# Cross-attention and FFN kernel: the keys spread evenly, 375 to each quadrant, from step 3 on

## The chip, the cores and the metric

The kernel runs on one core of a Trainium2 chip. The metric is device time in microseconds (us) of one execution, lower is better. The engines are called PE (matrix multiplication, with PEld for its weight loads), DVE (vector engine), ACT (scalar engine), POOL and SP; SP only issues DMAs here. Line numbers such as L970 are those of the kernel before; where rows of the changed kernel are shown, their numbers are its own.

## What is computed

For 32 batch items with 56 query rows of 512 and 1500 context rows (keys) of 512, all float32:

```python
def _L0_xattn_ref(text, features, Wq, bq, Wk, bk):
    Q = jnp.einsum('btx,dx->btd', text, Wq) + bq
    K = jnp.einsum('bpx,dx->bpd', features, Wk) + bk
    scores = jnp.einsum('btd,bpd->btp', Q, K) * scale
    attn = jax.nn.softmax(scores, axis=-1)
    return jnp.einsum('btp,bpd->btd', attn, features)

x = x + _L0_xattn_ref(_layernorm(x), ctx_4096, Wq, bq, Wk, bk)
x = x + jnp.einsum('bsi,io->bso', _layernorm(x), sign) * softplus(scale)
```

## The kernel before

A step handles two batch items (b = 0, 1), so there are 16 steps, p = 0 to 15. Steps 0 to 2 are written out, steps 3 to 10 are four passes of a loop of two steps, steps 11 to 15 are written out again. The two weight matrices of the attention are multiplied once at the start (`wqk`), so in each step only the queries are multiplied by it, and the raw context rows serve as keys and as values.

**Keys.** The 1500 rows of an item are three thirds of 500 rows. Row 4q + k of a third stands on partition q, place k (k = 0 to 3), so a third takes 125 partitions; the load (`load_keys`, L317) takes 128, whose last three hold the first rows of the next third and are not used. There are two buffers `keys[par]`. The loads of step p + 2 are issued by SP as the attention of step p releases each third (L360), six loads of 1 MB.

**Turning.** For the scores the feature dimension must stand on the partitions. DVE transposes 32x32 blocks (`turn`, L569): turn j (0 to 15) takes 32 features of all keys of both items into slot j % 12 of `turned`. There a partition quadrant (32 partitions) i holds the keys that came from partitions 32i to 32i + 31, column by column: third g, place k, and c = 0 to 31 within the quadrant. Of quadrant 3 only c = 0 to 28 are keys (29 = `REST`, since 125 = 3 x 32 + 29).

**Scores** (`score`, L948 to L972). For each turn j, four quadrants times two items are eight matmuls, each with 32 rows of contraction and 56 queries, into PSUM bank i of `scores`, rows b x 64. Three quadrants take 384 columns, quadrant 3 takes 12 x 29 = 348. The float32 matmul is two instructions in the profile, so a turn has 16 and a step 256. The unused columns of quadrant 3 are set to -1e30 once (L764), so their exponentials are zero.

**Behind the scores**, PE computes queries for later steps (L908), the feed-forward part of the step before (L979 to L983), the transposes of the probabilities (`transpose_probs`, L929, of which two of the three groups go through PSUM banks of `scores`), and the attention (`attend`, L944). DVE takes the row maximum (L669) for the softmax, ACT the exponentials (L471) and the copies of the transposed probabilities (L481, a helper at L423). PE's order in a step is: scores(p), queries, feed-forward(p - 1), transposes(p), attention(p). DVE turns the keys of step p + 1 in step p: turns 0 and 1 behind the softmax bias, up to turn 10 during the attention, and turns 11 to 15 in step p + 1, between the pieces of the residual and layer norm of step p. The first of them waits until the keys of step p + 1 are there (L577).

**SP's order** in a step p: wait for `x1_ready` (attention p - 1 done and residual added), load `x_res`; wait for `result_ready`, store the output of step p - 1; load an `x_norm` for a later step when its buffer is free (in steps 1 and 2 an additional one stands ahead of the store); then the six key loads of step p + 2. SP issues strictly in this order, and a wait holds all that stands behind it.

Of the kernel before, what the change touches and what calls it, by code (L numbers as in the profile page):

```python
# [24 lines left out]
def xattn_ffn_kernel(nc, x, ctx_in, Wq, bq, Wk, bk, sign, scale, out):  # L25
# [12 lines left out]
    MAIN = Q // 16 * 16  # L38
    REST = Q - (QUADS - 1) * QUAD
    GAPS = QUAD - REST  # L40
    assert Q * KT_N == S and KPG == C and 96 < Q < 128 and T <= HALF and STEPS % 2 == 0 and 6 <= AHEAD <= SLOTS < J

    x_v = x.rearrange("(n b) t d -> n b t d", b=2)
    out_v = out.rearrange("(n b) t d -> n b t d", b=2)
# [2 lines left out]
    with ExitStack() as stack:  # L47
# [106 lines left out]
        keys_loaded = [sem(f"keys_loaded{i}") for i in range(2)]  # L154
# [151 lines left out]
        def _(sp):  # L306
            def load_keys(p, par, g, loaded=None):
                for b in range(2):
                    dst = keys[par][:, g, b, :, :].rearrange("q k d -> q (k d)")
                    at = p * (2 * S) + (b * S + g * GK)  # L310
                    if is_last(p) and b == 1 and g == GROUPS - 1:
                        src = ctx_rows[at:at + GK, :].rearrange("(q k) d -> q (k d)", k=KPG)
                        sp.dma_start(dst[0:MAIN], src[0:MAIN]).then_inc(keys_loaded[par], 16)
                        sp.dma_start(dst[MAIN:Q], src[MAIN:Q]).then_inc(keys_loaded[par], 16)
                    else:
                        src = ctx_rows[bass.ds(at, 128 * KPG), :].rearrange("(q k) d -> q (k d)", k=KPG)
                        sp.dma_start(dst, src).then_inc(loaded or keys_loaded[par], 16)  # L317

            def store(p):
                dst = out_v[bass.ds(p, 1)].rearrange("n b t d -> (n b) t d")  # L320
# [100 lines left out]
        def _(act):  # L421
# [54 lines left out]
            def probs_copy(p, g):  # L476
                bank = (bank_b[:, :], scores[:, 0, :], scores[:, 1, :])[g]
                act.wait_ge(probsT_full, p * GROUPS + g + 1)
                if is_first(p):
                    act.wait_ge(signs_split, C)  # L480
                copy(probsT[0:Q, KPG * g:KPG * (g + 1), :],  # L481
                     bank[0:Q, 0:KPG * R].rearrange("q (k r) -> q k r", r=R)).then_inc(probsT_copied, 1)

            def y_to_quadrants(p):
                act.wait_ge(x1n_turned_ready, p + 1)
# [76 lines left out]
        def _(dve):  # L562
# [227 lines left out]
            def step(p, par, half):  # L790
# [106 lines left out]
        def _(pe):  # L897
# [25 lines left out]
            def transpose_probs(p):  # L923
                for g in range(GROUPS):
                    bank = (bank_b[:, :], scores[:, 0, :], scores[:, 1, :])[g]

                    pe.wait_ge(exp_ready, p * GROUPS + (1 if g == 0 else GROUPS))
                    for k in range(KPG):
                        mm = pe.transpose(bank[0:Q, k * R:(k + 1) * R], probs[0:R, KPG * g + k, 0:Q], ident[0:R, 0:R])  # L929
                    mm.then_inc(probsT_full, 1)  # L930

            def attend(p, par):
                if is_first(p):
                    pe.wait_ge(crep_ready, 1)
                else:
                    pe.wait_ge(x1_ready, p)
                for g in range(GROUPS):
                    pe.wait_ge(probsT_copied, p * GROUPS + g + 1)
                    if g == GROUPS - 1 and not is_first(p):

                        pe.wait_ge(result_ready, p)
                    for k in range(KPG * g, KPG * (g + 1)):
                        for b in range(2):
                            mm = pe.matmul(attended[b * HALF:b * HALF + T, :], probsT[0:Q, k, b * HALF:b * HALF + T],  # L944
                                           keys[par][0:Q, g, b, k - KPG * g, :], start=(k == 0), stop=(k == KT_N - 1))
                    mm.then_inc(attended_group, 1)

            def score(p, par):  # L948
# [3 lines left out]
                    pe.wait_ge(q_spread_act, p * 10)  # L952
                if not is_first(p):
                    pe.wait_ge(exp_ready, p * GROUPS)
                for j in range(J):
                    if is_first(p):
                        pe.wait_ge(first_q_spread_act, 2 * j + 2)
                    if is_first(p) and j % QUADS == 0:
                        pe.wait_ge(first_q_spread_dve, 2 * (j // QUADS) + 2)
                    pe.wait_ge(turned_ready, p * J + j + 1)  # L960
                    for i in range(QUADS):
                        n = REST if i == QUADS - 1 else QUAD
                        rows = slice(QUAD * i, QUAD * (i + 1))
                        columns = scores[:, i, 0:KT_N * QUAD].rearrange("p (g k c) -> p g k c", g=GROUPS, c=QUAD)
                        for b in range(2):
                            if j % QUADS == i:
                                q = queries_of[rows, q_place(p, par), j // QUADS, b, :]
                            else:
                                q = qT[rows, (j - i) % QUADS - 1, j // QUADS, b, :]
                            mm = pe.matmul(columns[b * HALF:b * HALF + T, :, :, 0:n], q,  # L970
                                           turned[rows, j % SLOTS, :, b, :, 0:n], start=(j == 0), stop=(j == J - 1))
                    mm.then_inc(turned_used, 1)  # L972

            def feed_forward(p):
# [117 lines left out]
```

## Time and profile before

| | |
|---|---|
| time, median of 3 runs | 499.33 us (496.6 to 499.34) |
| the profiled execution's own time | 497.35 us |
| its span in the profile | 495.6 us |
| PE busy | 485.3 us (98%) |
| DVE busy | 387.4 us (78%) |
| ACT busy | 305.7 us (62%) |
| DMA | 233 GB/s mean |
| chain that ended last: PE | 84% (attention L944 32%, scores L970 31%, queries L908 9%) |
| the same chain: DMA 8%, DVE 3%, ACT 2% | |

The chain that ended last is followed back from the last instruction: at each step to what released it, or to the instruction before it on its engine. Times in the rows are microseconds from the start of the span. The granted TensorE clock is shown as 9 (90% of full speed or more) in every one of the page's 40 slices but the fourth, an 8.

### The profile page before, as it was taken

To read this page: it belongs to the slowest core of one execution; us is meant where nothing else is said; L and a number is where in the kernel's file an instruction comes from. 1 tells how busy PE (TensorE), PEld (TensorE's weight loads), DVE (VectorE), ACT (ScalarE), POOL (GpSimd) and SP (SyncE) were. 2 spreads that over 40 slices of the span, in tenths; PEclk is the share of its full clock that TensorE was granted. 3 is DMA by queue.
4 is the path that set the end of the run, shared out by engine and by line. 5 is a ranking of instruction groups with operands and counts; after the bars stand their busy time and mean duration, and the time that the engine had idled before them with its cause. 6 is when DMAs were issued, how large, how long until landed. Compare 5 with 4: busy or idle time off the path is not lost.

```text
span 495.6 us, 14047 instructions
## 1 busy us (share of the span) xinstructions
PE 485.3 (98%) x5680; PEld 278.3 (56%) x5680; DVE 387.4 (78%) x624; ACT 305.7 (62%) x801; POOL 31.9 (6%) x92
## 2 busy tenths in 40 slices
PE   8988999999999999999999999999999999999997
PEld 5656364583656646473655647364564747365545
DVE  2897979879887978787896978788698777778623
ACT  3293848747685766679496666768576636447420
POOL 1100001101101000000101000010100000000000
PEclk9998999999999999999999999999999999999999
DMA  8996774927659293856739293765919375680000
GB/s 277 396 395 263 263 304 145 407 71 284 264 182 385 52 421 116 329 213 230 333 113 425 63 385 144 300 261 184 382 27 414 127 306 224 233 314 20 21 19 19
DMA packets 22316, 115.35 MB, mean 233 GB/s; under 512 B 3481, under 2 KB 3705, under 8 KB 9993
## 3 DMA queue, kind: packets, MB, share of 16 engines
q1 hardware_dynamic: 21636, 114.52, 59.6%
q8 instruction: 28, 0.46, 0.4%
q10 hardware_dynamic: 642, 0.29, 0.2%
q14 instruction: 10, 0.08, 0.1%
HBM read 111.13 MB, written 3.67 MB: 232 GB/s over the span
## 4 chain that ended last, share of the span: by engine, by line
PE 84%; DMA 8%; DVE 3%; ACT 2%; SPq 1%; issue 1%; DVEq 0%
PE attended L944 32%; PE scores L970 31%; PE bank_c L908 9%; DMA keys<-in_ctx 4%; DMA x_norm<-in_x 4%; PE scores L929 3%; PE bank_a L979 2%; PE bank_a L980 2%; PE bank_a L983 2%; ACT probs L471 1%; PE bank_b L929 1%; DVE gmax L669 1%; SPq L317 1%; PE bank_b L908 1%; ACT qT L423 0%
## 5 line engine op out<-in xcount | busy, mean ns | idle before, releaser
L569 DVE STREAM_TRANSPOSE turned<-keys 128x768 f32<-128x768 f32 x244 | 219.1, 948 | 2.4
L970 PE MATMUL scores<-turned,qT 32*56 32x384 f32 (+1 forms) x3072 | 171.3, 477 | 1.6 <-issue 1.3
L944 PE MATMUL attended<-keys,probsT 125*56 125x512 f32 x768 | 168.3, 594 | 0.6 <-ACT probsT L423 0.6
L970 PE MATMUL scores<-turned,queries_of 32*56 32x384 f32 (+1 forms) x1024 | 159.8, 478 | 1.5 <-DVE turned L583 1.5
L970 PEld LDWEIGHTS scores<-turned,qT 32*56 32x56 f32 x3072 | 90.7, 124 | 51.2 <-issue 24.4
L423 ACT ACTIVATE probs<-probs 32x128 f32<-32x128 f32 (+1 forms) x240 | 72.1, 301 | 76.5 <-DVE probs L710 71.0
L944 PEld LDWEIGHTS attended<-keys,probsT 125*56 125x56 f32 x768 | 54.3, 130 | 102.3 <-issue 100.7
L423 ACT ACTIVATE qT<-queries_of 32x448 f32<-32x448 f32 (+2 forms) x182 | 95.6, 525 | 9.2 <-DVE queries_of L627 2.8
L970 PEld LDWEIGHTS scores<-turned,queries_of 32*56 32x56 f32 x1024 | 63.2, 124 | 27.7 <-issue 18.6
L471 ACT ACTIVATE probs<-scores,ebias 120x512 f32<-120x512 f32 x48 | 32.4, 685 | 47.3 <-DVE ebias L675 47.3
L423 ACT ACTIVATE xnT<-xn_turned 32x128 f32<-32x128 f32 (+1 forms) x192 | 56.3, 293 | 6.6 <-DVE xn_turned L617 2.1
L908 PE MATMUL bank_c<-xnT,wqk 128*128 128x224 f32 (+1 forms) x272 | 49.6, 339 | 0.6 <-ACT xnT L423 0.6
L908 PEld LDWEIGHTS bank_c<-xnT,wqk 128*128 128x128 f32 x272 | 45.0, 199 | 9.2 <-issue 8.3
L690 DVE SCALAR_TENSOR_TENSOR x<-attended,rinv,x_res 120x512 f32<-120x512 f32 x16 | 11.9, 746 | 42.9 <-PE attended L944 42.9
L669 DVE TENSOR_REDUCE gmax<-scores 120x4 f32<-120x1536 f32 x16 | 28.1, 1755 | 3.5 <-PE scores L970 3.5
L715 DVE TENSOR_TENSOR x1nT_low<-probs,x1nT_high 128x480 fp32r<-128x480 f32 x15 | 9.9, 659 | 25.9 <-ACT x1nT_high L423 25.9
L979 PE MATMUL bank_a<-signs_high,x1nT_high 128*120 128x512 f32 x60 | 25.8, 430 | 0.0
L398 POOL TENSOR_TENSOR yvar<-ymv,eps 120x1 f32<-120x1 f32 x16 | 3.0, 189 | 341.5 <-DVE ymv L698 341.5
L980 PE MATMUL bank_a<-signs_low,x1nT_high 128*120 128x512 f32 x60 | 23.6, 393 | 0.0
L929 PE MATMUL scores<-ident,probs 120*125 120x120 f32 x128 | 16.7, 273 | 0.6 <-ACT probs L471 0.6
L423 ACT ACTIVATE probsT<-bank_b 125x480 f32<-125x480 f32 x16 | 9.1, 571 | 12.4 <-PE bank_b L929 12.4
L423 ACT ACTIVATE probsT<-scores 125x480 f32<-125x480 f32 x32 | 16.5, 571 | 0.3 <-PE scores L929 0.3
(122 smaller groups left out, 347.3 us busy)
## 6 DMA issues: line engine op xcount, KB each, us to landing
keys<-in_ctx SPq DMA_DIRECT2D x95, 1024.0 KB, 8.3
x_res<-in_x SPq DMA_DIRECT2D x34, 112.0 KB
out<-x1n SPq DMA_DIRECT2D x30, 112.0 KB
x_norm<-in_x SPq DMA_DIRECT2D x28, 112.0 KB
keys<-in_ctx SPq DMA_DIRECT2D x1, 896.0 KB
keys<-in_L_xattn_Wk SPq DMA_DIRECT2D x1, 768.0 KB, 5.8
keys<-in_L_xattn_Wq SPq DMA_DIRECT2D x1, 768.0 KB, 7.9
probsT<-in_L_ffn_sign SPq DMA_DIRECT2D x2, 256.0 KB, 22.2
```

Source lines behind the costliest of these rows:

```text
L423: return nc.scalar.activation(out_ap, in_ap, ACT.Copy)
L471: nc.scalar.activation(probs[0:R, KPG * g:KPG * (g + 1), :].rearrange("r k (i c) -> r i k c", c=QUAD), scores[0:R, :, KPG * QUAD * g:KPG * ...
L569: nc.vector.transpose(turned[:, j % SLOTS, :, :, :, :].rearrange("p g b k c -> p (g b k) c"), keys[par][:, :, :, :, QUAD * j:QUAD * (j + 1 ...
L669: nc.vector.reduce_max(gmax[0:R, :], scores[0:R, :, 0:KT_N * QUAD], AX_X).then_inc(gmax_ready, 1)
L690: nc.vector.scalar_tensor_tensor(out=x1[0:R, :], in0=attended[0:R, :], scalar=rinv[0:R, :], in1=x_res[0:R, :], op0=ALU.mult, op1=ALU.add). ...
L908: mm = pe.matmul(bank[:, (yc - y0) * n * 2 * T:(yc - y0 + 1) * n * 2 * T], wqk[:, xc, yc * 128:(yc + 1) * 128], xnT[:, at:at + n, xc, :, : ...
L929: mm = pe.transpose(bank[0:Q, k * R:(k + 1) * R], probs[0:R, KPG * g + k, 0:Q], ident[0:R, 0:R])
L944: mm = pe.matmul(attended[b * HALF:b * HALF + T, :], probsT[0:Q, k, b * HALF:b * HALF + T], keys[par][0:Q, g, b, k - KPG * g, :], start=(k ...
L970: mm = pe.matmul(columns[b * HALF:b * HALF + T, :, :, 0:n], q, turned[rows, j % SLOTS, :, b, :, 0:n], start=(j == 0), stop=(j == J - 1))
L979: pe.matmul(bank_a[0:R, :], x1nT_high[:, c, :], signs_high[:, c, :], start=(c == 0), stop=False)
L980: pe.matmul(bank_a[0:R, :], x1nT_high[:, c, :], signs_low[:, c, :], start=False, stop=False)
L983: mm = pe.matmul(bank_a[0:R, :], x1nT_low[:, c, :], signs_high[:, c, :], start=False, stop=(c == C - 1))
```

## The change

From step 3 on, each quadrant gets 375 keys (125 of each third) in place of 384, 384, 384 and 348. Of quadrants 0 to 2 the last three c of place k = 3 (rows on partitions 29 to 31 of each quadrant) are no longer scored there. These nine rows of each third and item are loaded once more from the context, onto partitions 125 to 127, places k = 0 to 2, where before the first rows of the next third lay. The column count of a matmul is then 3 x 125 in every quadrant; the columns 125 to 127 of each third hold -1e30.

- `move_keys` on SP: for each third it waits until its two loads have landed (`keys_loaded` is now one semaphore for each buffer and third) and issues two copies, one for each item, of 3 partitions x 3 rows x 512. They count on `keys_moved`, six copies a step.
- In step p (2 to 14) SP moves the keys of step p + 1: third 0 at the start of the step, thirds 1 and 2 behind the load of `x_res` (in step 2 behind the additional `x_norm`).
- From step 3's keys on, the first turn waits for the six copies (`keys_moved`) in place of the loads.
- In step 2, once, DVE waits for the three copies of the transposed probabilities and sets the gap columns of all four banks (L874 of the changed kernel). PE's scores from step 3 on wait for it.
- The transposes of the probabilities take all 128 columns and stand 128 apart in PSUM, not 120, so that they leave the gap columns alone; their copies and the attention take 128 partitions, not 125.

```diff
+            def move_keys(p, par, half, g):
+                sp.wait_ge(keys_loaded[par][g], half * 32 + par * 32 + (16 if is_last(p) and g == GROUPS - 1 else 0))
+                for b in range(2):
+                    at = p * (2 * S) + b * S + g * GK
+                    rows = ctx_rows[bass.ds(at, GK), :].rearrange("(q k) d -> q k d", k=KPG)[REST:REST + GAPS * QUAD, KPG - 1, :]
+                    sp.dma_start(keys[par][Q:128, g, b, 0:GAPS, :],
+                                 rows.rearrange("(i m) d -> i m d", m=QUAD)[:, 0:GAPS, :]).then_inc(keys_moved[par], 16)
...
             def step(p, par, half):
+                nxt = (p + 1, 1 - par, half + par)
+                if not (is_one(p, 0, 1) or is_last(p)):
+                    move_keys(*nxt, 0)
                 if not is_first(p):
                     sp.wait_ge(x1_ready, p)
                     load_x(sp, p, x_res, x_res_loaded)
                 if is_one(p, 1, 2):
                     next_x(2 * p + 2)
+                if not (is_one(p, 0, 1) or is_last(p)):
+                    move_keys(*nxt, 1)
+                    move_keys(*nxt, 2)
...
-                    dve.wait_ge(keys_loaded[par], half * 96 + par * 96 + (16 if is_last(p) else 0))
+                    if is_early(p):
+                        for g in range(GROUPS):
+                            dve.wait_ge(keys_loaded[par][g], half * 32 + par * 32)
+                    else:
+                        dve.wait_ge(keys_moved[par], half * 96 + par * 96 - 96)
...
                 row_sums(p)
+                if is_one(p, LOOP - 1):
+                    dve.wait_ge(probsT_copied, (p + 1) * GROUPS)
+                    nc.vector.memset(
+                        scores[:, :, 0:KT_N * QUAD].rearrange("p i (g c) -> p i g c", g=GROUPS)[:, :, :, COLS:KPG * QUAD],
+                        LOW).then_inc(psum_set, 1)
...
-                        mm = pe.transpose(bank[0:Q, k * R:(k + 1) * R], probs[0:R, KPG * g + k, 0:Q], ident[0:R, 0:R])
+                        mm = pe.transpose(bank[:, k * 128:k * 128 + R], probs[0:R, KPG * g + k, :], ident[0:R, 0:R])
...
+                if not is_early(p):
+                    pe.wait_ge(psum_set, 2)
...
+                            columns = scores[b * HALF:b * HALF + T, i, 0:KT_N * QUAD]
+                            if not is_early(p):
+                                columns = columns.rearrange("p (g c) -> p g c", g=GROUPS)[:, :, 0:COLS]
+                                k_rows = turned[rows, j % SLOTS, :, b, :, :].rearrange("p g k c -> p g (k c)")[:, :, 0:COLS]
+                            else:
+                                n = REST if i == QUADS - 1 else QUAD
+                                columns = columns.rearrange("p (g k c) -> p g k c", g=GROUPS, c=QUAD)[:, :, :, 0:n]
+                                k_rows = turned[rows, j % SLOTS, :, b, :, 0:n]
+                            mm = pe.matmul(columns, q, k_rows, start=(j == 0), stop=(j == J - 1))
```

On SP, the written-out step 2 before, from its load of `x_res` (L303 is any load of x, L322 the store, L317 a key load):

```order
L303 DMA x_res<-in_x 56x512 x2
L303 DMA x_norm<-in_x 56x512 x2
L322 DMA out<-x1n 56x512 x2
L317 DMA keys<-in_ctx 128x2048 x4
L303 DMA x_norm<-in_x 56x512 x2
L317 DMA keys<-in_ctx 128x2048 x2
```

The same step in the changed kernel, from its first move on (L330 is a copy of `move_keys`, L308 a load of x, L336 the store, L322 a key load):

```order
L330 DMA keys<-in_ctx 3x3x512 x2
L308 DMA x_res<-in_x 56x512 x2
L308 DMA x_norm<-in_x 56x512 x2
L330 DMA keys<-in_ctx 3x3x512 x4
L336 DMA out<-x1n 56x512 x2
L322 DMA keys<-in_ctx 128x2048 x4
L308 DMA x_norm<-in_x 56x512 x2
L322 DMA keys<-in_ctx 128x2048 x2
```

The copies of third 0 now stand ahead of the load of `x_res`, those of thirds 1 and 2 behind the load of `x_norm`, which waits for DVE.

On DVE, step 2 before, from the second addition of the query bias to the statistics of the next x (L655 query bias, L569 turns, L721 output of step 1, L681 and L683 row sums, L594 statistics):

```order
L655 TENSOR_TENSOR queries_of<-bank_b,qbias 128x2x2x112
L569 STREAM_TRANSPOSE turned<-keys 128x768 x2
L721 SCALAR_TENSOR_TENSOR x1n<-bank_a,ygain,x 120x512
L681 TENSOR_REDUCE rsum<-gsum 120x1
L683 RECIPROCAL rinv<-rsum 120x1
L569 STREAM_TRANSPOSE turned<-keys 128x768 x2
L594 BN_STATS xstat<-x_norm 120x6
```

The same stretch in the changed kernel (L589 turns, L874 the memset of the gap columns):

```order
L679 TENSOR_TENSOR queries_of<-bank_b,qbias 128x2x2x112
L589 STREAM_TRANSPOSE turned<-keys 128x768 x2
L745 SCALAR_TENSOR_TENSOR x1n<-bank_a,ygain,x 120x512
L705 TENSOR_REDUCE rsum<-gsum 120x1
L707 RECIPROCAL rinv<-rsum 120x1
L874 MEMSET scores 128x4x3x3
L589 STREAM_TRANSPOSE turned<-keys 128x768 x2
L618 BN_STATS xstat<-x_norm 120x6
```

Only the memset is new; it stands with its wait between the row sums and turns 2 and 3. The two turns ahead of it now wait for `keys_moved`.

## Rows read from the trace of the kernel before

**Rows 1.** Chain of waits, the looped step 6: start us, us, what.
```profile
206.50 10.49 PE scores L970 x240
216.98 3.22 PE bank_c L908 x16
...
224.30 10.44 PE attended L944 x48
```

**Rows 2.** Chain of waits, steps 3, 4, 11 and 13.
```profile
118.62 10.29 DMA x_norm<-in_x
...
130.79 0.89 PE scores L970 x9
...
149.51 11.00 PE scores L970 x238
...
357.53 0.26 issue
...
405.16 10.59 PE scores L970 x224
```

**Rows 3.** Line L970, three quarters of its matmuls: ns min/median/max, start us, forms.
```profile
L970 PE MATMUL scores<-turned,qT x3072: 448/481/526, 28.1 to 470.1; 32*56 32x384 f32 x170, 32*56 32x348 f32 x22
```

**Rows 4.** Timeline of DVE, looped step 6: start us, us, engine, line, operation [idle before <-releaser].
```profile
216.46 0.66 DVE L715 TENSOR_TENSOR x1nT_low<-probs,x1nT_high 128x480 fp32r<-128x480 f32 x1 [1.56 <-ACT x1nT_high L423]
217.10 1.76 DVE L669 TENSOR_REDUCE gmax<-scores 120x4 f32<-120x1536 f32 x1
...
221.31 1.83 DVE L569 STREAM_TRANSPOSE turned<-keys 128x768 f32<-128x768 f32 x2
...
234.97 0.75 DVE L690 SCALAR_TENSOR_TENSOR x<-attended,rinv,x_res 120x512 f32<-120x512 f32 x1 [2.46 <-PE attended L944]
```

**Rows 5.** Timeline of DVE, row maxima of steps 13, 14 and 15.
```profile
415.77 1.76 DVE L669 TENSOR_REDUCE gmax<-scores 120x4 f32<-120x1536 f32 x1 [0.18 <-PE scores L970]
...
443.29 1.76 DVE L669 TENSOR_REDUCE gmax<-scores 120x4 f32<-120x1536 f32 x1 [0.28 <-PE scores L970]
...
470.70 1.76 DVE L669 TENSOR_REDUCE gmax<-scores 120x4 f32<-120x1536 f32 x1 [0.18 <-PE scores L970]
```

**Rows 6.** Stretches: us; busy us of PE, PEld, DVE, ACT, POOL; PEclk, DMA share, GB/s.
```profile
100.00:101.00 1.00, 1.00 (x7) 1.00 (x6) 1.00 (x2) 0.00 (x0) 0.00 (x0) 1.00 0.39 98
...
216.00:218.00 2.00, 2.00 (x31) 1.25 (x13) 1.54 (x2) 0.43 (x1) 0.00 (x0) 1.00 0.52 168
218.00:220.00 2.00, 2.00 (x13) 2.00 (x11) 1.90 (x5) 0.66 (x2) 0.00 (x0) 1.00 0.00 0
```

**Rows 7.** DMA issues: out<-in, queue, count, KB each, us from issue to landing.
```profile
smalls<-in_L_xattn_bq ACTq DMA_DIRECT2D x1, 2.0 KB, 3.4
...
smalls<-in_L_ffn_scale ACTq DMA_DIRECT2D x1, 0.5 KB, 6.4
```

**Rows 8.** Waits of SP's queue: us in total, times, longest us.
```profile
SPq L47 <- DMA out<-x1n: 1.5, 1, 1.5
```

**Rows 9.** Timeline of SP's queue, steps 1 and 2.
```profile
88.76 0.83 SPq L317 DMA_DIRECT2D keys<-in_ctx  x2
...
102.80 1.19 SPq L303 DMA_DIRECT2D x_norm<-in_x  x2
```

**Rows 10.** Timeline of DVE, steps 2 and 3.
```profile
106.33 1.83 DVE L569 STREAM_TRANSPOSE turned<-keys 128x768 f32<-128x768 f32 x2
...
109.50 1.82 DVE L569 STREAM_TRANSPOSE turned<-keys 128x768 f32<-128x768 f32 x2
...
120.95 0.75 DVE L690 SCALAR_TENSOR_TENSOR x<-attended,rinv,x_res 120x512 f32<-120x512 f32 x1 [0.30 <-PE attended L944]
...
128.93 0.69 DVE L594 BATCH_NORM_STATS2 xstat<-x_norm 120x6 f32<-120x512 f32 x1 [1.46 <-DMA x_norm<-in_x]
```

**Rows 11.** Timeline of ACT, step 2.
```profile
109.89 1.03 ACT L423 ACTIVATE probsT<-scores 125x480 f32<-125x480 f32 x2
```

**Rows 12.** Line L764, the memset of the kernel's start: ns min/median/max, start us.
```profile
L764 DVE MEMSET scores<- x1: 88/88/88, 24.0 to 24.0; 128x36 f32 x1
```

More of the change, by code:

```diff
@@ L40, in xattn_ffn_kernel @@
     GAPS = QUAD - REST
-    assert Q * KT_N == S and KPG == C and 96 < Q < 128 and T <= HALF and STEPS % 2 == 0 and 6 <= AHEAD <= SLOTS < J
+    COLS = GK // QUADS
+    assert Q * KT_N == S and KPG == C and GAPS == QUADS - 1 < KPG and COLS == KPG * QUAD - GAPS and T <= HALF and STEPS % 2 == 0 and 6 <= AHEAD <= SLOTS < J
     x_v = x.rearrange("(n b) t d -> n b t d", b=2)
@@ L153, in xattn_ffn_kernel @@
         first_loaded = [sem(f"first_loaded{g}") for g in range(GROUPS)]
-        keys_loaded = [sem(f"keys_loaded{i}") for i in range(2)]
+        keys_loaded = [[sem(f"keys_loaded{i}_{g}") for g in range(GROUPS)] for i in range(2)]
+        keys_moved = [sem(f"keys_moved{i}") for i in range(2)]
         x_norm_loaded = sem("x_norm_loaded")
@@ L312, in load_keys @@
                         src = ctx_rows[at:at + GK, :].rearrange("(q k) d -> q (k d)", k=KPG)
-                        sp.dma_start(dst[0:MAIN], src[0:MAIN]).then_inc(keys_loaded[par], 16)
-                        sp.dma_start(dst[MAIN:Q], src[MAIN:Q]).then_inc(keys_loaded[par], 16)
+                        sp.dma_start(dst[0:MAIN], src[0:MAIN]).then_inc(keys_loaded[par][g], 16)
+                        sp.dma_start(dst[MAIN:Q], src[MAIN:Q]).then_inc(keys_loaded[par][g], 16)
                     else:
                         src = ctx_rows[bass.ds(at, 128 * KPG), :].rearrange("(q k) d -> q (k d)", k=KPG)
-                        sp.dma_start(dst, src).then_inc(loaded or keys_loaded[par], 16)
+                        sp.dma_start(dst, src).then_inc(loaded or keys_loaded[par][g], 16)
+            def move_keys(p, par, half, g):
[5 more added lines that the diff above has]
+                                 rows.rearrange("(i m) d -> i m d", m=QUAD)[:, 0:GAPS, :]).then_inc(keys_moved[par], 16)
             def store(p):
@@ L480, in probs_copy @@
                     act.wait_ge(signs_split, C)
-                copy(probsT[0:Q, KPG * g:KPG * (g + 1), :],
-                     bank[0:Q, 0:KPG * R].rearrange("q (k r) -> q k r", r=R)).then_inc(probsT_copied, 1)
+                copy(probsT[:, KPG * g:KPG * (g + 1), :],
+                     bank.rearrange("q (k r) -> q k r", k=KPG)[:, :, 0:R]).then_inc(probsT_copied, 1)
             def y_to_quadrants(p):
@@ L943, in attend @@
                         for b in range(2):
-                            mm = pe.matmul(attended[b * HALF:b * HALF + T, :], probsT[0:Q, k, b * HALF:b * HALF + T],
-                                           keys[par][0:Q, g, b, k - KPG * g, :], start=(k == 0), stop=(k == KT_N - 1))
+                            mm = pe.matmul(attended[b * HALF:b * HALF + T, :], probsT[:, k, b * HALF:b * HALF + T],
+                                           keys[par][:, g, b, k - KPG * g, :], start=(k == 0), stop=(k == KT_N - 1))
                     mm.then_inc(attended_group, 1)
@@ L961, in score @@
                     for i in range(QUADS):
-                        n = REST if i == QUADS - 1 else QUAD
                         rows = slice(QUAD * i, QUAD * (i + 1))
-                        columns = scores[:, i, 0:KT_N * QUAD].rearrange("p (g k c) -> p g k c", g=GROUPS, c=QUAD)
                         for b in range(2):
@@ L969, in score @@
                                 q = qT[rows, (j - i) % QUADS - 1, j // QUADS, b, :]
-                            mm = pe.matmul(columns[b * HALF:b * HALF + T, :, :, 0:n], q,
-                                           turned[rows, j % SLOTS, :, b, :, 0:n], start=(j == 0), stop=(j == J - 1))
+                            columns = scores[b * HALF:b * HALF + T, i, 0:KT_N * QUAD]
[7 more added lines that the diff above has]
+                            mm = pe.matmul(columns, q, k_rows, start=(j == 0), stop=(j == J - 1))
                     mm.then_inc(turned_used, 1)
```

## Prediction

> **What bounds the kernel now.** I read the chain of waits first. In the looped steps it holds nothing but PE: in step 6 the scores run from 206.50 for 10.49 us, then queries, feed-forward, transposes, and the attention from 224.30 for 10.44 us [rows 1], and the next step begins where that ends. So a microsecond off PE's scores is a microsecond off the step, as long as nobody else becomes late. The reader should next look for the scores that are not of that length. In step 3 the chain runs through a load of `x_norm` of 10.29 us from 118.62 on, behind which the last nine instructions of the scores start only at 130.79; step 4's scores take 11.00 us; in step 11 PE waits 0.26 us for nothing that the profile shows; in step 13 the scores take 10.59 us [rows 2]. From step 13 on PE has less between scores and transposes, and the row maximum joins the chain.
>
> Then the timelines of DVE and SP tell how much cover each new wait has. In step 6 DVE finishes `x1nT_low` and begins the row maximum at 217.10 without waiting for the scores; it begins the first turn of the next keys at 221.31; and before the residual it waits 2.46 us for the attention [rows 4].
>
> **What a column costs.** A step's scores are 16 turns, so one turn takes 10.49 / 16 = 0.656 us for 384 columns in the widest quadrants [rows 1]. The attention is 24 matmuls of 512 columns, two for each place of a third, one for each item: 12 pairs in 10.44 us, 0.870 us a pair. A pair is two items times two instructions, which is also what each quadrant has in a turn. If the quadrants run side by side, the two differ in columns alone: (0.870 - 0.656) / (512 - 384) = 1.675 ns a column, which leaves 0.656 - 384 x 1.675 ns = 0.012 us of a turn that is not columns. This is an estimate from those two rows. The matmul durations agree: the median is 481 ns, and the shortest, which are those of 348 columns, are 448 ns [rows 3], so 36 columns fewer are 33 ns, 0.92 ns a column of an instruction against 1.675 / 2 = 0.84. (Ends of matmuls are modelled, so I use the starts, that is, the lengths of the stretches.) The 12 pieces of 29 columns show no price of being in pieces; 3 pieces of 125 I take as free too. The bound is no gain at all, if pieces or issue set the pace (a rival below).
>
> **The change, part by part.** *Scores of steps 3 to 15.* The widest quadrant falls from 384 to 375 columns: 9 x 1.675 ns = 15.1 ns a turn, x 16 = 0.241 us a step. That the fourth quadrant grows from 348 to 375 costs nothing, since it ends with the others. Where it reaches the end:
> - Steps 5 to 10 and 12 are bound by PE throughout: 7 x 0.241 = 1.69 us. The row maximum does not come sooner, as `x1nT_low` holds it [rows 4], but it is not on the chain there.
> - Steps 4 and 11 have the longer scores of [rows 2], 0.5 us and some more over 10.49, with waits named "issue". If these end at a fixed time, the gain is lost there; if not, it is kept. I take half: 0.24 us.
> - Steps 13 to 15: the row maximum waits for the scores for 0.18, 0.28 and 0.18 us [rows 5]; before that it would wait for `x1nT_low`, which is as late as before. So 0.18 + 0.24 + 0.18 = 0.60 us.
> - Step 3: its last matmuls wait for the load of `x_norm` [rows 2], so nothing.
>
> *The copies on SP.* Six more a step, at 0.83 / 2 = 0.42 us each to issue [rows 9]. Their landing is not in the trace; the nearest rows are the wait for the last output, 1.5 us [rows 8], and a load of 2 KB at the kernel's start, 3.4 us from its issue [rows 7]. I take 3.4 us, as it is a load from the same memory and counted to the landing; the other end is the 6.4 us of the third small load [rows 7]. In step 6 the DMA engines are busy for 0.52 of the 2 us from 216, and idle from 218 on [rows 6], so the last third has landed at about 217.1. Both copies of it are issued by 217.9, the last at 217.5; with 1.5 us they are there at 219.0, with 3.4 us at 220.9. The first turn wants them at 221.31. Cost: nothing, and behind that lies DVE's wait of 2.46 us before the residual, now 2.2 us. What SP has behind the copies, the store, waits for DVE's output of the step, later than the first turn, so SP is not late for it. `x_res` may start late behind the wait for third 0; it is needed a whole step later. The Trainium skill ("DMA: Bandwidth & Descriptors", section "Latency and other measured facts") gives some 2 us as the fixed cost of a DMA, most of it the write receipt; no row here isolates it, and it lies between the two bounds. By it the copies would be there at 219.5, and the sum below would be 2.5 us in place of 2.3, since step 3's loss would go.
>
> *Step 2 is the one exception.* There the copies of thirds 1 and 2 stand behind an `x_norm` load that waits for DVE's normalisation. It is issued from 102.80 for 1.19 us [rows 9], and the keys are by then there (the DMA share falls to 0.39 in 100 to 101 [rows 6]). Four copies follow: 103.99 + 4 x 0.42 = 105.7, the last issued at 105.2 and landed between 106.7 and 108.6. The first turn began at 106.33 [rows 10], so it is 0.4 to 2.3 us late. Behind it stands the memset, 0.09 us for the same number of elements [rows 12], whose wait ends with ACT's copies at 110.92 [rows 11]; the turns that began at 109.50 begin at 111.0 to 111.7, so 1.5 to 2.2 us late. DVE is 0.30 us early for the residual of step 2 [rows 10], so 1.2 to 1.9 us of lateness enter step 3. PE's first 11 turns there are ready long before. The lateness meets DVE's wait of 1.46 us for `x_norm` at 128.93 [rows 10], which nothing of the change makes later. What is left, 0 to 0.4 us, goes to the end of step 3's scores. I take 0.2 us.
>
> *Transposes, their copies, attention.* Same column counts and instruction counts; 128 partitions in place of 125. I take nothing. The bound: feed-forward and transposes together fill the 4.1 us from the end of step 6's queries, 220.20, to 224.30 [rows 1], and 3/125 of all that would be 0.1 us a step.
>
> **Sum.** 1.69 + 0.24 + 0.60 - 0.2 = 2.3 us. The profiled execution took 497.35 us by its own time (495.6 us of span and 1.75 us around it), so it would take 495.0 us. That execution lies between the runs shown, 496.6 to 499.34 us with a median of 499.33; the same sum from the median is 497.0 us. I take the middle, 496.0 us.
>
> **Rivals.**
> 1. *Columns do not set the pace.* The 16 instructions of a turn start 0.656 / 16 = 41 ns apart, and if PE's issue or the weight loads of 32-row tiles set that, 375 columns take as long as 384. For it: each matmul instruction brings a weight load of its own, whatever its columns. Against it: the attention, where instructions are 217 ns apart, gives a price a column that accounts for the turn to 0.012 us. The time would be that of before, 497.4 from its own time, 498.3 on my scale.
> 2. *The copies come too late in every step*, and this one ends slower. Place: the first turn behind `keys_moved`, at 221.31 in step 6. Slack: 221.31 - 217.5 = 3.8 us of landing, then DVE's 2.2 us; it decides from a landing of 6.0 us. At 6.4 us it costs 0.4 us in each of steps 4 to 12, 3.6 us, against the 2.3 gained: 499.6 where before is 498.3 on my scale; at 7.0 us it costs 9 us, so 505.0. For it: the third small load took 6.4 us. Against it: that was at the start beside the weights, and here the queue is empty from 218 on [rows 6]. By the skill's page named above (section "Why a DMA increments its semaphore by 16 and not by 1") a copy whose outer size is 3 runs on 3 engines only; it would make the copies a little slower, and no row here shows it.
> 3. *Step 2's lateness does not die in step 3*: the longer landing of 6.4 us puts the first turn at 111.6, 5.3 us late, of which 0.30 and 1.46 are covered: 3.5 us lost once, 496.0 + 3.5 = 499.5.
>
> **How the numbers follow.** Forecast 0.70, rival 1 0.12, rival 2 0.08, rival 3 0.10. The forecast's own range: at best all thirteen scores give 0.241, 3.1 us, from the lowest run 496.6 that is 493.5; at worst 0.24 and step 3's 0.4 are lost, 1.9 us from 499.34, so 497.4. Rivals 1 and 3 reach to 499.3 and 499.5. I give 493.6 to 499.6, which leaves out rival 2 and about as much again for the runs' own spread. About 1% is what a measurement of this kernel can tell from no change, 5 us here; the scores have no more than 3.1 us to give, so faster by over 1% takes a scatter of runs: 0.05. Slower by over 1% needs rival 2 with 7 us or two rivals at once: 0.05. Within 1%: 0.90.
>
> **What would show it.** Step 6's scores in the chain at 10.25 us in place of 10.49, over the whole loop a step of 28.0 us in place of 28.2; if they stay at 10.49, rival 1. The first turn of each step without a wait on a DMA; if it names `keys`, and DVE's wait before the residual is gone, rival 2. In step 2 the turns behind the memset at 111 to 112; the end of step 3's scores still behind `x_norm`. The row maxima of steps 13 to 15 without their 0.18 to 0.28 us of waiting. The prediction would be wrong above all if pieces of 125 columns cost time that pieces of 29 do not show.

## The result and the profile after

| | before | changed |
|---|---|---|
| median of 22 runs each | 496.99 us (494.44 to 499.39) | 492.91 us (491.18 to 496.56) |
| ratio, 95% interval | | 0.9929 [0.9906, 0.9952] |
| span of the profiled execution | 495.6 us | 494.3 us |
| PE busy | 485.3 us | 483.1 us |

The kernel became 0.71% faster, between 0.48 and 0.94%, that is 2.4 to 4.7 us: within 1%, as forecast, but by more than the 2.3 us of the sum, and 492.91 us lies below the range of 493.6 to 499.6.

The two spans differ by only 1.3 us, because the profile of the changed kernel lost more time in its first 61 us; a second profile of the same kernel did not (below). From the start of step 1's scores to the end it is 495.6 - 59.52 = 436.08 us before and 494.3 - 61.45 = 432.85 us after, 3.2 us less.

The chain of waits of the changed kernel in the looped step 6, which answers to [rows 1]:

```profile
208.21 10.26 PE scores L1009 x256
218.47 3.23 PE bank_c L938 x16
...
224.47 0.41 PE bank_b L960 x4
224.88 0.82 PE scores L960 x8
225.70 10.45 PE attended L975 x48
```

The scores are 0.23 us shorter (10.49 before). The next step begins at 236.14: 27.93 us a step, where it was 234.74 - 206.50 = 28.24. So 0.31 us of each looped step are gone, and 0.23 of them are scores. Nearly all of the other 0.08 lies ahead of the attention, in the two lines L960, the transposes of the probabilities, which take 1.23 us together. The same two lines of the kernel before:

```profile
222.99 0.43 PE bank_b L929 x4
223.42 0.87 PE scores L929 x8
```

They took 1.30 us, 0.07 more, though the new ones transpose more columns, not fewer. This was not in the forecast.

DVE in the changed kernel, timeline, steps 2 and 3, which answers to [rows 10]:

```profile
109.85 1.84 DVE L589 STREAM_TRANSPOSE turned<-keys 128x768 f32<-128x768 f32 x2 [1.49 <-DMA keys<-in_ctx]
...
112.92 0.95 DVE L589 STREAM_TRANSPOSE turned<-keys 128x768 f32<-128x768 f32 x1 [0.34 <-issue]
112.92 0.09 DVE L874 MEMSET scores<- 128x36 f32 x1
...
130.77 0.69 DVE L618 BATCH_NORM_STATS2 xstat<-x_norm 120x6 f32<-120x512 f32 x1 [0.30 <-DMA x_norm<-in_x]
```

The first turn waits 1.49 us for the copies, the memset 0.34 us more, and in step 3 the wait for `x_norm` has shrunk from 1.46 to 0.30 us: the lateness ends there, as the sum had it. In step 6 and in steps 13 to 15, which answer to [rows 4, 5]:

```profile
223.32 1.84 DVE L589 STREAM_TRANSPOSE turned<-keys 128x768 f32<-128x768 f32 x2 [0.28 <-DMA keys<-in_ctx]
...
236.38 0.75 DVE L714 SCALAR_TENSOR_TENSOR x<-attended,rinv,x_res 120x512 f32<-120x512 f32 x1 [1.86 <-PE attended L975]
...
414.95 1.76 DVE L693 TENSOR_REDUCE gmax<-scores 120x4 f32<-120x1536 f32 x1 [0.36 <-PE scores L1009]
...
419.77 1.84 DVE L589 STREAM_TRANSPOSE turned<-keys 128x768 f32<-128x768 f32 x2 [2.25 <-DMA keys<-in_ctx]
...
448.45 1.84 DVE L589 STREAM_TRANSPOSE turned<-keys 128x768 f32<-128x768 f32 x2 [3.59 <-DMA keys<-in_ctx]
...
459.20 0.75 DVE L714 SCALAR_TENSOR_TENSOR x<-attended,rinv,x_res 120x512 f32<-120x512 f32 x1 [0.27 <-PE attended L975]
...
469.53 1.76 DVE L693 TENSOR_REDUCE gmax<-scores 120x4 f32<-120x1536 f32 x1
```

The reader sees that the copies are late in every one of these steps, by 0.28 us in step 6 (0.28 to 0.76 in steps 5 to 10) and by 2.25 and 3.59 us in steps 13 and 14, and that each time DVE still stands waiting for the attention later, for 1.86 us in step 6 and at last for 0.27 us: the cover was nearly used up in one step, and held. In step 15 the row maximum (469.53) no longer waits for the scores at all. In step 13 it still does, for 0.36 us where it was 0.18, and in step 14 for 0.17, where it was 0.28: there the sign that the prediction named did not come.

### The profile page after: what moved, and what is told of

The parts are those of the page before. It is cut to its first block, busy times and chain, and to the rows that moved or that the text cites. A ratio compares the mean times of both kernels' runs of the same rounds, so it can differ in the third digit from the quotient of the medians.

```text
span 494.3 us, 14237 instructions
## 1 busy us (share of the span) xinstructions
PE 483.1 (98%) x5680; PEld 270.9 (55%) x5680; DVE 387.0 (78%) x625; ACT 305.7 (62%) x801; POOL 31.6 (6%) x92
## 4 chain that ended last, share of the span: by engine, by line
PE 83%; DMA 8%; DVE 3%; ACT 3%; SPq 2%; issue 1%; DVEq 0%
PE attended L975 33%; PE scores L1009 28%; PE bank_c L938 10%; DMA keys<-in_ctx 4%; DMA x_norm<-in_x 4%; PE scores L960 2%; PE bank_a L1018 2%; PE bank_a L1017 2%; PE bank_a L1021 2%; PE bank_b L960 1%; ACT probs L443 1%; ACT probs L491 1%; SPq L322 1%; DVE gmax L693 1%; PE bank_b L938 1%
## 5 line engine op out<-in xcount | busy, mean ns | idle before, releaser
L589 DVE STREAM_TRANSPOSE turned<-keys 128x768 f32<-128x768 f32 x244 | 219.2, 947 | 15.6 <-DMA keys<-in_ctx 12.8
L1009 PE MATMUL scores<-turned,qT 32*56 32x375 f32 (+2 forms) x3072 | 169.4, 475 | 2.3 <-issue 1.9
L975 PE MATMUL attended<-keys,probsT 128*56 128x512 f32 x768 | 168.5, 594 | 0.7 <-ACT probsT L443 0.7
L1009 PE MATMUL scores<-turned,queries_of 32*56 32x375 f32 (+2 forms) x1024 | 166.4, 475 | 1.4 <-DVE turned L607 1.4
L1009 PEld LDWEIGHTS scores<-turned,qT 32*56 32x56 f32 x3072 | 86.9, 123 | 57.3 <-issue 8.5
L975 PEld LDWEIGHTS attended<-keys,probsT 128*56 128x56 f32 x768 | 55.6, 130 | 102.1 <-issue 101.8
L1009 PEld LDWEIGHTS scores<-turned,queries_of 32*56 32x56 f32 x1024 | 64.5, 123 | 27.6 <-issue 14.9
L938 PEld LDWEIGHTS bank_c<-xnT,wqk 128*128 128x128 f32 x272 | 46.3, 205 | 9.1 <-issue 8.3
L714 DVE SCALAR_TENSOR_TENSOR x<-attended,rinv,x_res 120x512 f32<-120x512 f32 x16 | 11.9, 744 | 30.2 <-PE attended L975 30.2
L693 DVE TENSOR_REDUCE gmax<-scores 120x4 f32<-120x1536 f32 x16 | 28.1, 1754 | 3.1 <-PE scores L1009 3.1
L443 ACT ACTIVATE probsT<-scores 128x480 f32<-128x480 f32 x32 | 16.4, 570 | 0.3 <-PE scores L960 0.3
L960 PE MATMUL scores<-ident,probs 120*128 120x120 f32 x128 | 15.8, 266 | 0.7 <-ACT probs L491 0.7
L1021 PE MATMUL bank_a<-signs_high,x1nT_low 128*120 128x512 f32 x60 | 16.3, 392 | 0.0
```

Of the source, the lines that this page charges most:

```text
L443: return nc.scalar.activation(out_ap, in_ap, ACT.Copy)
L589: nc.vector.transpose(turned[:, j % SLOTS, :, :, :, :].rearrange("p g b k c -> p (g b k) c"), keys[par][:, :, :, :, QUAD * j:QUAD * (j + 1 ...
L693: nc.vector.reduce_max(gmax[0:R, :], scores[0:R, :, 0:KT_N * QUAD], AX_X).then_inc(gmax_ready, 1)
L714: nc.vector.scalar_tensor_tensor(out=x1[0:R, :], in0=attended[0:R, :], scalar=rinv[0:R, :], in1=x_res[0:R, :], op0=ALU.mult, op1=ALU.add). ...
L938: mm = pe.matmul(bank[:, (yc - y0) * n * 2 * T:(yc - y0 + 1) * n * 2 * T], wqk[:, xc, yc * 128:(yc + 1) * 128], xnT[:, at:at + n, xc, :, : ...
L960: mm = pe.transpose(bank[:, k * 128:k * 128 + R], probs[0:R, KPG * g + k, :], ident[0:R, 0:R])
```

## The experiments

**What the wider transposes do alone.**

```diff
-    mm = pe.transpose(bank[0:Q, k * R:(k + 1) * R], probs[0:R, KPG * g + k, 0:Q], ident[0:R, 0:R])
+    mm = pe.transpose(bank[:, k * R:(k + 1) * R], probs[0:R, KPG * g + k, :], ident[0:R, 0:R])
```

> The kernel before, with one edit: the transposes of the probabilities take all 128 columns in place of 125 (at the old spacing of 120 in PSUM; copies and attention unchanged). In the profile of the changed kernel the weight loads of these transposes take 140 ns in place of 189, and the twelve transposes of a step 1.23 us in place of 1.31. Theory 1 (the width of 128 alone does that): 140 ns here too, the twelve in 1.23 us, 0.07 us a step times 16, so 1.1 us faster. Theory 2 (the spacing of 128 in PSUM, or the 128 partitions of the copy, does it): 189 ns and no difference in time.

Ratio to the kernel before 0.9979 [0.9946, 1.0012], 1.0 us between the medians. The weight loads, grouped by line, tile and form (instructions, then busy us and mean ns of one), first of the kernel before, then of this one:

```profile
L929 PEld LDWEIGHTS scores<-ident,probs 120*125 120x125 f32 x128 | 15.2, 189 | 0.8 <-ACT probs L471 0.8
```

```profile
L929 PEld LDWEIGHTS scores<-ident,probs 120*128 120x128 f32 x128 | 13.7, 140 | 0.9 <-ACT probs L471 0.9
```

The kernel before had the shorter load already, in its transposes of x, which take 128 columns:

```profile
L901 PEld LDWEIGHTS bank_a<-ident,xn 120*128 120x128 f32 x8 | 0.9, 140 | 1.1 <-issue 1.1
```

The load falls from 189 to 140 ns by the width alone, at the old spacing; looped steps take 28.17 us, 0.07 less. Theory 1 holds in the profile. The time moved by 1.0 us, where 1.1 was expected, and its interval can't tell that from nothing.

**The copies taken away.**

```diff
-                if not (is_one(p, 0, 1) or is_last(p)):
-                    move_keys(*nxt, 0)
...
-                if not (is_one(p, 0, 1) or is_last(p)):
-                    move_keys(*nxt, 1)
-                    move_keys(*nxt, 2)
...
-                    if is_early(p):
...
-                        dve.wait_ge(keys_moved[par], half * 96 + par * 96 - 96)
+                    for g in range(GROUPS):
+                        dve.wait_ge(keys_loaded[par][g], half * 32 + par * 32 + (16 if is_last(p) and g == GROUPS - 1 else 0))
```

> The changed kernel without the copies of nine rows (none is issued; the first turn waits for the loads alone). Left out: partitions 125 to 127 hold rows of the next third, so nine keys of each third are wrong. In the profile of the changed kernel DVE waits 12.8 us in all for the copies ahead of the first turns. Theory 1 (that wait lies within DVE's wait for the attention before the residual): the wait goes, the one before the residual grows by as much, and the time stays within 0.5 us. Theory 2 (part of it reaches the end through step 3 and the last steps): 1 us faster or more.

Ratio 0.9925 [0.9893, 0.9957], beside the changed kernel's 0.9929. The waits in the profile, totals in us, times and the longest, of the changed kernel and of this one:

```profile
DVE x L714 <- PE attended L975: 30.2, 13, 11.2
DVE turned L589 <- DMA keys<-in_ctx: 12.8, 12, 3.6
```

```profile
DVE x L706 <- PE attended L967: 40.6, 13, 11.2
```

(L706 there is L714 here, the first use of the attention.) Of the 12.8 us that DVE waits for copies, 10.4 are taken from its wait for the attention, and the time does not move. From step 1's scores to the end it took 432.68 us against 432.85. Theory 1 holds: the copies are hidden.

**All but the columns.** The early form of the matmul is used in all steps:

```diff
-                            if not is_early(p):
+                            if False:
                                 columns = columns.rearrange("p (g c) -> p g c", g=GROUPS)[:, :, 0:COLS]
```

> The changed kernel with copies, waits, memset and wide transposes, but with the old columns in all steps (384, 384, 384 and 12 x 29), so that the copied rows are not scored. Theory 1: against the changed kernel it loses the columns alone, scores of 10.49 us in the loop in place of 10.26, 2 to 2.8 us slower than the changed kernel; against the kernel before it keeps the transposes' 1.1 us and pays for nothing else, so 0.5 to 1.1 us faster. Theory 2 (the copies and waits cost something that the columns hide): no faster than the kernel before, or slower.

Ratio 0.9969 [0.9942, 0.9996], 1.1 us between the medians: faster than the kernel before, and slower than the changed kernel by 0.9969 - 0.9929 = 0.4%, 2.0 us, though the two intervals overlap. The chain, step 8:

```profile
261.01 10.49 PE scores L1009 x241
```

Scores are back at 10.49 us, and looped steps take 28.17 us, as with the wider transposes alone, where the changed kernel takes 27.93. Theory 1 holds in the profile: in the loop the columns are worth 0.24 us a step, and copies, waits and the 128 partitions cost nothing there. For the whole kernel the times put the columns at about 2.0 us, the lower end of the expected 2 to 2.8, and can't settle it.

**Fewer columns.** 351 in place of 375:

```diff
-[:, :, 0:COLS]
+[:, :, 0:COLS - 8]
...
-[:, :, :, COLS:KPG * QUAD]
+[:, :, :, COLS - 8:KPG * QUAD]
```

> The changed kernel with 3 x 117 = 351 columns a quadrant in place of 3 x 125. Left out: eight more keys of each third in each quadrant get no weight. Theory 1 (columns set the pace, 1.675 ns a column and turn): looped scores of 10.26 - 24 x 1.675 ns x 16 = 9.62 us; a looped step 0.64 us shorter, 27.3 us, unless DVE, which waits about 1.2 us for the attention in the changed kernel, becomes the bound; 6 to 8 us faster than the changed kernel. Theory 2 (below some width issue or weight loads set the pace): scores above 9.8 us.

Ratio 0.9831 [0.9777, 0.9884]. The chain, steps 5 and 6:

```profile
175.65 0.76 DVE x L714
...
186.14 1.76 DVE gmax L693
...
192.44 10.51 PE attended L975 x48
202.95 9.62 PE scores L1009 x256
```

9.62 us, to the hundredth what 1.675 ns a column and turn give. Columns set the pace of the scores, down to 351 at least, and there is no price of the pieces. The time fell short of the expected 6 to 8 us: against the changed kernel the ratios differ by 0.98%, 4.9 us (too wide an interval to exclude 6), and from step 1's scores on the profiles differ by 4.6 us. Looped steps take 27.50 and 27.35 us in turn, where 27.3 was expected. In the longer ones the chain does not hold the scores any more; it runs from the residual on DVE (L714) through the layer norm, ACT's copies and the row maximum (L693) to the attention. That path lies only some 0.4 us (27.93 - 27.50) behind the changed kernel's PE, which bounds what fewer columns can still give.

**Other widths of the transposes.**

```diff
-    mm = pe.transpose(bank[0:Q, k * R:(k + 1) * R], probs[0:R, KPG * g + k, 0:Q], ident[0:R, 0:R])
+    mm = pe.transpose(bank[0:127, k * R:(k + 1) * R], probs[0:R, KPG * g + k, 0:127], ident[0:R, 0:R])
```

and the same with 96 and 112, where copies and attention take as many partitions.

> The kernel before, with transposes of the probabilities of 127 columns in place of 125. With 125 their weight loads take 189 ns, with 128 they take 140. Theory 1 (only the full 128 columns load fast): about 190 ns here, the twelve transposes of a step in 1.3 us. Theory 2 (it goes with the width in steps below 128): 140 to 150 ns.

> The kernel before, with transposes of the probabilities of 96 columns, a multiple of 32, in place of 125. Left out: the keys on partitions 96 to 124 (copies and attention take 96 partitions). Theory 1 (only the full 128 columns load fast): slower to load than 128 columns, so 145 ns or more (189 x 96 / 125 = 145). Theory 2 (any multiple of 32 loads fast): 140 x 96 / 128 = 105 ns.

> The kernel before, with transposes of the probabilities of 112 columns, a multiple of 16 but not of 32. Left out: the keys on partitions 112 to 124 (copies and attention take 112 partitions). Measured so far: 96 columns load in 126 ns, 125 in 189, 127 in 191, 128 in 140. Through 96 and 128 goes a line of 0.42 ns a column and 86 ns; 125 and 127 lie on 0.83 ns a column with the same 86. Theory 1 (multiples of 32 load at the first rate, others at the second): 86 + 112 x 0.83 = 179 ns. Theory 2 (multiples of 16 do): 86 + 112 x 0.42 = 133 ns.

One profile each, the line's loads (ns min/median/max):

```profile
L929 PEld LDWEIGHTS scores<-ident,probs x128: 185/191/191, 48.6 to 475.8; 120*127 120x127 f32 x128
```

```profile
L929 PEld LDWEIGHTS scores<-ident,probs x128: 124/127/128, 48.5 to 475.8; 120*96 120x96 f32 x128
```

```profile
L929 PEld LDWEIGHTS scores<-ident,probs x128: 130/133/135, 46.4 to 472.7; 120*112 120x112 f32 x128
```

127 columns load as slowly as 125, so it isn't the mere number. 96 columns fell between the two expectations (127 ns, against 145 or more and 105), which is how the line through 96 and 128, 86 ns and 0.42 ns a column, was found; 112 then lay on it (133 ns expected, 133 measured). So 96, 112 and 128 fit one rate, and 125 and 127 fit half of it if the same 86 ns lie under them. Multiples of 16 fit these five widths; multiples of 2, 4 or 8 would too, and no run tells them apart.

**Steps 2 and 3 put right.**

```diff
-                        if is_early(p) and g == (0 if is_first(p) else 1):
+                        if is_first(p) and g == 0:
                             next_x(2 * p + 3)
...
+                if is_one(p, 1, 2):
+                    act.wait_ge(xn_ready, 2 * p + 3)
+                    load_x(act, 2 * p + 3, x_norm, x_norm_loaded)
                 if is_early(p):
                     x_to_quadrants(x_of(p)[-1], (2, 1, 1)[p])
```

with step 2's copies ahead of its x_norm load on SP, and the memset behind turns 2 and 3 on DVE.

> The changed kernel with three edits around steps 2 and 3: the additional x_norm loads of steps 1 and 2 are issued by ACT, on another queue than the 4 MB of keys that they wait behind; SP issues step 2's copies ahead of its x_norm load; the memset stands behind turns 2 and 3. In the changed kernel DVE waits 0.62 and 0.30 us for x_norm ahead of the last turns of steps 2 and 3, 1.49 us for the copies in step 2 and 0.34 us ahead of the memset. Theory 1 (these waits hold the end of the scores of steps 2 and 3): they go, the scores of step 3 end 10.3 us after they begin in place of 10.8, and the kernel is 0.5 to 1.0 us faster than the changed kernel. Theory 2 (something else, such as ACT's copies, holds those scores or takes the gain back): within 0.3 us of the changed kernel.

> The changed kernel once more, beside the others of this call. Both theories: 0.4 to 0.95% faster than the kernel before. Whether the granted clock falls in step 0's queries shows in the stretches from 40 to 50 us: if the spread of the times comes from there, a profile without the fall has a span of about 491.5 us in place of 494.3, and the same lengths of looped steps, 27.93 us.

Ratios 0.9952 [0.9923, 0.9981] and 0.9910 [0.9877, 0.9944]. DVE's waits for x_norm and for step 2's copies are gone in the first, but no releaser took their place: step 2's scores, with the old columns, still took 11.15 us and step 3's 11.0, not the 10.49 and 10.26 of an undisturbed step. That is theory 2, but what holds these scores is not shown. From step 1's scores to the end the profile has 432.74 us, against 433.22 for the changed kernel beside it and 432.85 in its first profile. This is no gain that can be measured.

The second profile of the changed kernel has a span of 490.3 us, 4.0 less than the first, with looped steps of 27.93 us in both. The chains of the two ahead of step 1, the first profile, then this one:

```profile
33.57 0.49 issue
...
39.57 1.43 issue
...
43.07 6.71 PE bank_c L938 x32
...
51.01 10.45 PE attended L975 x48
```

```profile
41.42 3.83 PE bank_c L938 x32
...
46.57 10.51 PE attended L975 x48
```

The attention of step 0 begins 4.4 us earlier in the second: 2.9 us are the queries, and the other 1.5 go with the two standstills of PE, 1.9 us together. In the first, the stretches at the queries (PEclk is the third number from the end):

```profile
40.00:42.00 2.00, 0.99 (x14) 0.41 (x15) 0.24 (x3) 0.00 (x0) 0.74 (x2) 1.00 1.03 430
42.00:44.00 2.00, 1.37 (x8) 1.14 (x8) 1.93 (x3) 0.54 (x1) 0.00 (x0) 0.58 0.94 393
44.00:46.00 2.00, 2.00 (x12) 2.00 (x10) 2.00 (x5) 1.78 (x5) 0.00 (x0) 0.50 0.54 213
```

The granted clock fell from 1.00 to 0.50, the 1.2 of 2.4 GHz, behind a stretch in which PE stood still for half of the time.

**Spare matmuls against that.**

```diff
                 if is_one(p, 0):
+                    keep_warm(bank_b, 8, ident)
                     pe.wait_ge(xT_copied, pe_x_count(1))
```

> The changed kernel with eight spare matmuls (128 x 128) on PE in step 0, between the transposes of x and the queries, where PE waits 0.63 us for ACT. Two profiles of the changed kernel differ by 4.0 us of span, all of it ahead of step 1: in the longer one PE stands still for 0.49 and 1.43 us in step 0's scores without a named releaser, and its queries take 6.71 us at half the clock, 3.83 us in the other. Theory 1 (the wait for ACT behind those stalls lets the clock fall): the queries take 3.83 us in the profile even where the stalls are there, and the times keep to the lower end, median below 492.5 us. Theory 2 (the stalls alone decide it): times from 491 to 497 us as before, 0 to 0.5 us slower for the spare matmuls.

> The same eight spare matmuls in the kernel with the three edits around steps 2 and 3 (x_norm loads of steps 1 and 2 on ACT's queue, step 2's copies ahead of its x_norm load, the memset behind turns 2 and 3). From the start of step 1's scores to the end that kernel took 432.74 us in its profile, the changed kernel 433.22 and 432.85. Theory 1: 0 to 0.5 us faster than the run with the spare matmuls alone. Theory 2: no difference that can be measured.

> The changed kernel with the three edits around steps 2 and 3 and three spare matmuls in step 0 in place of eight. The eight took 1.79 us on PE in a wait of 0.63 us and the clock kept its upper level behind them, though PE had stood still for 0.64 and 1.43 us. Theory 1 (three, 0.67 us, are enough to keep the clock up and cost nothing): the queries of step 0 take 3.7 to 3.9 us, and the ratio to the kernel before is 0.990 or lower, better than the changed kernel's 0.991 and 0.993. Theory 2 (too few, or the stalls of PE ahead of them are what spreads the times): the ratio is within 0.991 to 0.996 like the others.

The chain of the first of the three:

```profile
33.58 0.64 issue
...
39.72 1.43 issue
...
42.59 1.79 PE bank_b L1027 x16
44.38 3.56 PE bank_c L938 x32
```

The standstills are there, of 0.64 and 1.43 us, and the clock stayed at 1.00; the queries ran at the upper level. So far theory 1. But the spare matmuls take 1.79 us in a wait of 0.63, and the ratio is 0.9971 [0.9945, 0.9996], a median of 493.93 us in place of less than 492.5: no gain, and the times still run from 492.25 to 496.63 us. The longest of them had a granted clock of 1.00 over the whole execution, so the fall of the clock is not all that spreads the times. With the edits of steps 2 and 3 besides it is 0.9947 [0.9915, 0.9978], with three spare matmuls in place of eight 0.9931 [0.9903, 0.9959], span 489.2 us, the shortest of all profiles of the full computation. But that profile has neither standstill in step 0, so it does not show that three are enough, and its ratio is the changed kernel's. None of these is shown to be better than the changed kernel.

## Why the prediction was wrong, point by point

- *Scores, 0.241 us a step.* Measured 0.23; the price of a column, read from two rows, held at 375 and at 351 columns. In steps 5 to 10 and 12 it is 7 x 0.23 = 1.6 us, forecast 1.69. Right. Rival 1 fell.
- *Steps 4 and 11, half of the gain.* Step 4 went from 28.76 to 28.80 us, so nothing. Step 11 went from 29.24 to 28.37, but with the old columns it also took 28.42 and with the wide transposes alone 28.58, so most of those 0.87 us belong to one long step in the profile of before, and 0.05 to 0.2 us are the columns'. For the two steps together that is at most one step's 0.23, which is what half meant. In the profiles with 384 or 375 columns step 4's scores took 10.6 to 11.6 us and step 11's 10.3 to 11.9, so one pair of profiles can't size this term.
- *Steps 13 to 15, 0.60 us.* From step 13 to the end the profile took 90.44 us before and 90.14 after, 0.30, of which up to 0.2 can be three steps of transposes. The scores there took 10.77 and 10.54 us in steps 13 and 14, longer than in the loop as they were before, and in step 15 the row maximum waits for `x1nT_low`, as the sum had it. Oversized by 0.3 to 0.5 us.
- *Step 2 and 3, 0.2 us lost.* The first turn 1.49 us late (0.4 to 2.3 forecast), the memset's place, the end at `x_norm`: right. The loss was not at the end of step 3's scores: they took 10.97 us before and 10.93 after. Steps 1 to 4 together took 118.75 us before and 118.83 after, though the transposes should have given 0.07 in each, so some 0.4 us went there; in the second profile of the changed kernel they took 119.44. Where it goes stays open.
- *The copies, nothing.* Right, and shown by taking them away. Their landing was 3.4 us in step 6, where the last is issued by 219.87 and the turn starts at 223.32. But it is no one number: it was 2.6 to 3.8 us in steps 5 to 10, 3.0 in step 2, and 2.0 to 2.1 in steps 3 and 11 to 14. The small load of [rows 7] was the good row for the first of these. The Trainium skill's 2 us ("DMA: Bandwidth & Descriptors", section "Latency and other measured facts") is what steps 3 and 11 to 14 show, and in step 6 it would have had them there in time; there the measurement decides. The long waits of steps 13 and 14 are thus not slow copies: SP issues them late, behind the loads of the keys. In step 14 DVE is ready for the turn at 448.45 - 3.59 = 444.86, and the last copy is issued only by 446.34; without the copies DVE still waits 0.62 us there, for the loads themselves. Rivals 2 and 3 fell, but in step 14 the cover was down to 0.27 us.
- *"Transposes, their copies, attention. ... I take nothing; the bound" 0.1 us a step of loss.* This is the term of the sum that was mis-sized. It was bounded on one side only. It is a gain of 0.07 us in each looped step, and so 1.1 us if all 16 steps have it. The row that would have bounded it on the other side stood in the profile of the kernel before, the 140 ns of L901 shown with the first experiment. The Trainium skill ("TensorE: Matmul & The Clock Gate", section "LDWEIGHTS (loading the stationary operand)") has the time of a load go with the number of columns; here 128 columns load in 140 ns and 125 in 189, and the measurement decides.
- *The scale.* "I take the middle, 496.0 us": I put the kernel before at 498.3 us, between the profiled execution and the median of three runs. Over 22 runs its median is 496.99. That is 1.3 us of the miss of 3.1; the other 1.8 are the gain, 4.1 us between the medians in place of 2.3. With the transposes' 1.1 in the sum it would have been 3.4 us, and 2.9 to 3.1 with steps 13 to 15 at their measured size; the ratio's 3.5 us, 2.4 to 4.7, holds both. On the measured scale the range would have begun at 492.3 and held the time.

So the mechanism of the columns was right, and the prediction failed in two places: one term taken as nothing that was a gain, and a scale from three runs that spread over 2.7 us.

## What to carry to other kernels

Where a change widens an operand to a round size as a side effect, bound that term on both sides, and look for a row that already has the new width: here the width of 128 alone was about a third of the gain, by the profile's 1.1 us of 3.5. Price a column from two rows of the same engine that differ in columns; from rows of 384 and 512 columns it gave the scores of 375 and 351 to about 0.01 us. Before more columns are taken away, look for the path that comes next: here it lay some 0.4 us behind. And before a sum is set on a scale, look at how far the shown runs lie apart: where they spread by more than the sum, the forecast is one of a difference, and the range has to carry the scale.

## What the hardware showed unexpectedly

Weight loads of these float32 transposes run at 0.42 ns a column on top of 86 ns for 96, 112 and 128 columns, and at twice that a column for 125 and 127, if these have the same 86. The 128x128 loads of plain float32 matmuls lie near the slower line too, at 190 ns (L1000) and 199 ns (L908) in the profile of the kernel before.

In the first profile of the changed kernel the small loads of 18 KB took 2.0 to 2.1 us from the end of the last issue to the waiting turn in steps 3 and 11 to 14, and 2.6 to 3.8 us in steps 5 to 10; why is not shown.

In step 0, between 33 and 42 us, PE sometimes stands still for 0.5 and 1.4 us with nothing named that it waits for, while the DMA engines are fully busy, as they are in the profiles without a standstill; after that the clock may fall to its lower level for the queries. Where step 0's scores took up to 12.2 us, which is so in six of the profiles without spare matmuls, the queries took 3.83 us; in the other five, with 13.0 to 14.1 us of scores, they took 5.40 to 6.71. Ahead of step 1 the two profiles of the changed kernel differ by 4.4 us, which the queries (2.9) and the standstills (1.9) can account for. With spare matmuls in the wait behind the standstill the clock stayed at the upper level in the one profile where both standstills were there. What causes the standstills, and what else spreads the times, stays open.
